# A gated delta-rule layer with FFN: features of a head pair swapped across the halves of TensorE's array, keys turned on TensorE, FFN layers and orders of all engines rearranged

### Which function is being tuned?

```
xn = layernorm(x)                              # y = x + attn(xn) + ffn(xn)
# attn: z = layernorm(xn)*w + b; q, k, v, gates a, aR per feature; beta, gamma per head
# 16 heads of 64 features; per token t, kn = k / |k|:
pred = S^T kn;  r = clip(v - pred, -1, 1)
S = a * S;   S += beta  * kn (v - S^T kn)^T;   o  = S^T q
R = aR * R;  R += gamma * kn (r - R^T kn)^T;   o += R^T q
attn = xn + o @ Wo.T
# ffn: h = silu(xn W1^T s1) * (xn W2^T s2); h = gelu(h H1^T s); h = gelu(h H2^T s); h W3^T s3
```

### What does the change do?

`after` differs in these parts:

- Keys: before, K^ of a pair was copied by DMA into two tiles of 128 rows with zeros in the other head's half (`KtD`), and a product contracted over 128 rows. Now a product contracts over the 64 rows of its head only. In the columns of Wq, Wk, Wa and WaR the two heads of a pair are swapped, so features of head h lie on partitions of half 1-h, while tokens and values of head h stay on half h. A matmul over features uses rows 1-h and columns h of the array; one over tokens uses rows h and columns h.
- Keys for the state's update: before, ScalarE scaled them (`to_end`), they went through DRAM (`keys_out`, `keys_in`) and VectorE turned them. Now TensorE multiplies them with diagonal matrices of the decays (`turn_keys`), which GpSimd makes (`to_end`), and ScalarE copies the result (`keep_keys`).
- Outputs from the state and from the chunk itself are issued inside `s_y`, `s_s`, `r_y`, `r_s`, alternating between the two kinds of matmul; `s_o` and `r_o` are gone. `s_p`'s state part moves into `s_w`.
- Level 0 of the inverses (`level0_nx`, `level0_zd`) runs by itself. The code could also weave it into `products_s` and `products_r` of another quad (their argument `m`); no call does.
- `keep_clock` and `keep_warm` are gone.
- FFN: its first two layers run at the start, in four other PSUM banks, with silu made of exp, log and exp; the third and last layers run beside quads 4 to 6.
- The norms use `bn_stats`/`bn_aggr`; ScalarE and VectorE wait for fewer buffers (`ksq`, `n2`, `Kt` x2, product tiles x4, `kendT` x3 have their own space).
- In place of `body(k)`, each engine has a written-out list of its steps.

```
-    KtD = ring("KtD", 2, NM * 96); kend, kend_in, k_dram
+    Kt = ring("Kt", 2, NM * 96); ends = sb("ends", 12 * C)

-def products(n, g):
-    need(pe, "k_spread", (n + 1) * 2 * 16)
-    pe.matmul(... [hd[h]] ..., KtD[h][:, m*96 + i*SUB : ... + C], rhs)          # 128 rows
+def products_s(n, c, m=None):
+    for j in range(4):                                                           # p, i = j // 2, j % 2
+        for h in range(2):
+            f = hd[1 - h]
+            ins = pe.matmul(... [hd[h]] ..., Kt[n % 2][f, o:o + C], rhs[f])      # 64 rows
+        if m is not None:
+            nx0_pair(m, 4 * c + j)

+def turn_keys(n, u):
+    need(pe, "ends", n + 1)
+    for j in range(6):
+        for h in range(2):
+            pe.matmul(dst[hd[h], j*C:(j+1)*C], Kt[n % 2][f, o:o + C], ends[f, (m*3 + c)*C:(m*3 + c + 1)*C])

-def keep_clock(half, cols):
-    if cols:
-        pe.matmul(IV[0:SUB, first:first + cols], ident[:, 0:SUB], cst[:, 0:cols])

 def s_y(n, c):
+    for p in range(2):
+        if c:
+            for h in range(2):
+                pe.matmul(OB[hd[h], ...], pc(Sst[c % 2], p)[f, :], kqf(n, QF_S, p, c)[f, :], ...)
+        for h in range(2):
+            pe.matmul(SB[hd[h], ...], zf(n, 0, c, p)[hd[h], :], pc(w, p)[hd[h], :], ...)

+def s_s(n, c):
+    for p in range(2):
+        if c:
+            s_out_own(n, c, p)
+        if c < 3:
+            for h in range(2):
+                pe.matmul(SB[hd[1 - h], ...], kendT[n % NKT][hd[h], o:o + C], pc(yS[c % 2], p)[hd[h], :], ...)

 # TensorE's list, its start and its end
+turn(0); turn(1); first_layer(0); beta_gamma(); first_layer(1); project_a(0); project_k(0); first_layer(2); ...
+norms(0); second_layer(0, 0); project_v(0); second_layer(0, 1); project_k(1); project_a(1); second_layer(1, 0); ...
...
+s_w(7, 3); r_y(7, 2); s_y(7, 3); r_s(7, 2); s_s(7, 3); s_p(7, 3); r_w(7, 3); r_y(7, 3); r_s(7, 3); project_out(7)
```

More of the change, by code:

```diff
@@ L68 @@
     "ld_bg": "beta's and gamma's weights and biases loaded",
-    "dve_link": "VectorE's last step of the norms", "consts_set": "VectorE's small constants",
-    "root_set": "ScalarE's first root", "stat_ready": "variances (first, second norm)", "rstd_sq": "deviations", "xn_ready": "normed rows (first, second norm)",
+    "consts_set": "VectorE's small constants",
+    "root_set": "ScalarE's first root", "stat_ready": "variances (first, second norm)", "rstd_sq": "deviations", "bn_sums": "sums of each row", "rstd": "one over the deviations", "xn_ready": "normed rows (first, second norm)",
     "xnT_ps": "norm tiles turned in PSUM", "xnT_sb": "they are in SBUF",
-    "bg_ps": "beta's and gamma's products", "bg_add": "their biases added", "bg_exp": "exp(-z) of beta and gamma", "bg_one": "plus one", "bg_ready": "beta and gamma in place", "nba": "negated decay biases",
-    "up_ps": "up and gate products of 128 hidden units", "silu_sb": "silu of the gate", "h1_sb": "hidden layer 1",
+    "bg_ps": "beta's and gamma's products", "bg_add": "their biases added", "bg_exp": "exp(-z) of beta and gamma", "bg_one": "plus one", "bg_ready": "beta and gamma in place", "nba": "negated decay biases and gate scales",
+    "up_ps": "up and gate products of 128 hidden units", "silu_e": "exp(-z) of the gate, and the log of one more (2 each)", "silu_sb": "sigmoid of the gate", "hs_sb": "silu of the gate", "h1_sb": "hidden layer 1",
     "g1_ps": "products of layer 2", "g1_sb": "their gelu", "g2_ps": "products of layer 3", "g2_sb": "their gelu",
@@ L79 @@
     "zeroed": "GpSimd's zeros", "ready": "buffers of attention hold their zeros",
-    "x_zeroed": "x_dram holds zeros",
+    "x_zeroed": "x_dram holds zeros", "rows_cleared": "the product buffer on the norms' rows holds zeros",
     "w_even": "projection weights of quads of heads 0 and 2", "w_odd": "of 1 and 3", "wo_loaded": "rows of Wo",
@@ L89 @@
     "e_rel": "decays from the anchor", "e_k": "decays to the anchor", "e_full": "decays from the chunk's begin, and of the chunk",
-    "k_spread": "K^ of each head with zeros for the other of its pair (2 DMAs)", "kdiag": "K^ of the own half", "kfar": "K^ of the first half for the second",
+    "kdiag": "K^ of the own half", "kfar": "K^ of the first half for the second",
     "kk": "k's operands", "kp": "k's operands of the predictions", "qq": "q's operands", "kf": "k against the state", "ea1": "one over S's gate", "kfull": "operands against the state",
-    "kend": "k decayed to the chunk's end", "k_out": "it is in DRAM", "k_in": "back with its halves of tokens on partitions (4 DMAs)", "kT": "turned",
+    "ends": "decays to the chunk's end as diagonal matrices", "kT_ps": "k decayed to the chunk's end, turned, in PSUM (2)", "kT": "in SBUF (2)",
     "pr_ps": "products in PSUM (6 a quad)", "pr_sb": "masked in SBUF (6 a quad)", "n_sb": "N times beta or gamma (2 a quad)",
@@ new lines, in clear_x, with load_wo, blocks_out @@
+            def clear_x():
+                sp.wait_ge(s["ready"], 1)
+                sp.dma_start(x_dram.rearrange("r e m a b -> (r e m) (a b)"), XF[:, :]).then_inc(s["x_zeroed"], 16)
+            def load_wo(g):
+                need(sp, "out_ps", g * B)
+                sp.dma_start(v3(wo[:, :], 2), woT[g * 2 * P:(g + 1) * 2 * P, :].rearrange("(p r) m -> r p m", p=2)).then_inc(s["wo_loaded"], 16)
+            def blocks_out(n, y):
+                need(sp, "n_sb", 2 * n + y + 1)
+                if y == 0:
+                    need(sp, "n_in", (n - 1) * 2 * 16)
+                for e in range(4):
+                    quad, own = slice(e * SUB, (e + 1) * SUB), slice(e % 2 * SUB, (e % 2 + 1) * SUB)
+                    src = (AS, AR)[y][n % NPR][quad, :].rearrange("p (m k t) -> p m k t", m=2 * NCH, t=C)[:, :, 0, own]
+                    sp.dma_start(n_dram[n % 2, e, y * 2 * NCH:(y + 1) * 2 * NCH].rearrange("m s t -> s m t"), src).then_inc(s["n_out"], 16)
@@ new lines, in lanes_in @@
+            def lanes_in(n):
+                need(sp, "n_out", (n + 1) * 8 * 16)
+                need(sp, "lane_step", n * LANE_STEPS)
+                half_lanes = 4 * NM
+                for j in range(2):
+                    run = slice(j * (LANE_W + BASE), j * (LANE_W + BASE) + LANE_RUN)
+                    sp.dma_start(lane_n[j * half_lanes:(j + 1) * half_lanes, 0:LANE_RUN],
+                                 n_dram[n % 2].rearrange("e m s t -> (e m) (s t)")[:, run]).then_inc(s["n_in"], 16)
@@ L318, in lanes_in @@
[L318 to L326, removed]
@@ L580, in level0_nx @@
                     need(pe, "acc_add", n - 1)
-                keep_clock(half, KEEP_L0NX[half])
-                for m, y, c, p in matrices(half):
-                    for h in range(2):
-                        ins = pe.matmul(v3(IV[hd[h], m * SUB:(m + 1) * SUB], 2), prod(n, y, c, p, 0)[hd[h], :],
-                                        v4(XF[hd[h], m * C:(m + 1) * C], 2, 2)[:, :, 0], start=True, stop=True)
-                if half:
+                    if n == 0:
+                        pe.wait_ge(s["g1_sb"], HT)
@@ L587, in level0_nx, with zd0_pair @@
+                y, c, p = j // 8, j // 2 % NCH, j % 2
+                for h in range(2):
+                    ins = pe.matmul(v3(IV[hd[h], j * SUB:(j + 1) * SUB], 2), prod(n, y, c, p, 0)[hd[h], :],
+                                    v4(XF[hd[h], j * C:(j + 1) * C], 2, 2)[:, :, 0], start=True, stop=True)
+                if j == NM - 1:
                     ins.then_inc(s["nx0"], 1)
-            def level0_zd(n, half):
-                if half == 0:
+            def zd0_pair(n, j):
+                if j == 0:
@@ L602, in level1_nx @@
-            def level1_nx(n, half):
-                if half == 0:
-                    need(pe, "xc", n + 1)
-                keep_clock(half, KEEP_L1NX[half])
-                for m, y, c, p in matrices(half):
+                for h in range(2):
+                    ins = pe.matmul(v3(IV[h * DH:h * DH + P0W, j * SUB:(j + 1) * SUB], 2), Xc[hd[h], j * P0W:(j + 1) * P0W],
+                                    v4(Zf[n % 2][hd[h], j * C:(j + 1) * C], 2, 2)[:, :, 1], start=True, stop=True)
+                if j == NM - 1:
+                    ins.then_inc(s["zd0"], 1)
@@ new lines, in products_r @@
+            def products_r(n, u, m=None):
+                free_products(n, NCH + u)
+                dst = (PR0, PR1)[u]
+                for j in range(8):
+                    c, p, i = 2 * u + j // 4, j // 2 % 2, j % 2
+                    rhs = v3(kq[:, :], 5)[:, 3:5, p * T + c * C + i * SUB:p * T + c * C + (i + 1) * SUB]
+                    for h in range(2):
+                        f = hd[1 - h]
+                        o = ((2 + p) * NCH + c) * 96 + i * SUB
+                        w = (j // 4 * 2 + p) * 2 * C
+                        ins = pe.matmul(v3(dst[hd[h], w:w + 2 * C], 2)[:, :, i * SUB:(i + 1) * SUB], Kt[n % 2][f, o:o + C], rhs[f], start=True, stop=True)
+                    if j == 7:
+                        ins.then_inc(s["pr_ps"], 1)
+                    if m is not None:
```

(66 more changed lines are left out.)

960 lines of the change are left out of this document (339 added, 621 removed).

### What does the profiler show before the change?

How to read it: one execution, slowest core, us unless ns; L and a number is a source line. 1 busy time by engine, 2 the same in 40 slices (tenths; PEclk the granted TensorE clock), 3 DMA queues, 4 the chain that set the end, 5 groups by cost and what they waited for, 6 DMA issues and landing times.

```text
span 401.0 us, 14566 instructions; the slowest of 8 cores (391.3 to 401.0 us)
## 1 busy us (share of the span) xinstructions
PE 342.3 (85%) x6290; PEld 248.8 (62%) x6290; DVE 233.7 (58%) x488; ACT 132.4 (33%) x270; POOL 164.5 (41%) x315
## 2 busy tenths in 40 slices
PE   0566574488896999999999999999999889999985
PEld 0343253265575778778877886866776446575575
DVE  4423829559588759866975976885564221333153
ACT  1235436454353335325423732630321101011100
POOL 9305308859753654581754567257100160000000
PEclk9975559579998999999999999999999969999999
DMA  7100212415423522434461253355217611100000
GB/s 194 42 23 0 39 42 68 105 33 126 107 51 97 157 58 42 123 82 94 108 146 33 38 137 70 66 148 118 55 18 168 186 23 32 55 2 3 2 15 15
DMA packets 47407, 29.23 MB, mean 73 GB/s; under 512 B 36464, under 2 KB 43248, under 8 KB 47344
## 3 DMA queue, kind: packets, MB, share of 16 engines
q1 hardware_dynamic: 46752, 28.00, 29.3%
q10 hardware_dynamic: 592, 0.30, 0.3%
HBM read 13.94 MB, written 8.06 MB: 55 GB/s over the span
## 4 chain that ended last, share of the span: by engine, by line
PE 70%; DVE 11%; issue 6%; DMA 6%; ACT 3%; SPq 2%; POOL 0%; DVEq 0%; ACTq 0%; POOLq 0%
PE bank L560 10%; PE bank L569 5%; PE bank L438 4%; PE bank L450 4%; PE bank L584 3%; PE bank L650 3%; PE bank L526 3%; DMA kend_in<-k_dram 3%; DMA KtD<-Kt 3%; PE bank L685 2%; PE bank L597 2%; PE bank L749 2%; PE bank L610 2%; PE bank L672 2%; PE bank L623 2%
## 5 line engine op out<-in xcount | busy, mean ns | idle before, releaser
L1283 POOL TENSOR_TENSOR lane_t<-lane_n,lane_x 128x15 f32<-128x15 f32 (+7 forms) x120 | 38.6, 322 | 58.2 <-DMA lane_n<-n_dram 49.3
L560 PE MATMUL bank<-kq,KtD 128*64 128x64 f32 (+1 forms) x1024 | 47.8, 247 | 10.6 <-DMA KtD<-Kt 8.3
L560 PEld LDWEIGHTS bank<-kq,KtD 128*64 128x64 f32 x1024 | 41.4, 145 | 17.5 <-issue 15.5
L1286 POOL TENSOR_TENSOR lane_x<-lane_x,lane_t 128x15 f32<-128x15 f32 (+7 forms) x120 | 38.0, 317 | 9.4
L1240 POOL TENSOR_TENSOR dk<-cum 128x512 f32<-128x512 f32 x8 | 9.6, 1196 | 69.5 <-DVE cum L969 69.5
L569 PE MATMUL bank<-cst 128*32 128x256 f32 (+2 forms) x96 | 29.7, 391 | 1.6 <-DVE Xc L1049 0.9
L1028 DVE COPY_PREDICATED AS<-cst,bank 128x384 f32<-128x384 int32 x32 | 18.5, 584 | 16.0 <-PE bank L560 16.0
L1448 ACT ACTIVATE kend<-Kt,ek 128x64 f32<-128x64 f32 x96 | 23.7, 334 | 0.0
L1256 POOL TENSOR_TENSOR KQF<-efull,kn 128x768 f32<-128x768 f32 x8 | 19.6, 2450 | 5.7 <-ACT efull L1422 5.7
L969 DVE TENSOR_TENSOR_SCAN cum<-rst,dk 128x512 f32<-128x512 f32 x16 | 19.4, 1212 | 2.4 <-ACT dk L1397 2.4
L1113 DVE TENSOR_TENSOR yS<-bank,betas 128x128 f32<-128x128 f32 x32 | 9.1, 284 | 19.7 <-PE bank L650 19.7
(11 more groups left out here) (162 smaller groups left out, 811.3 us busy)
## 6 DMA issues: line engine op xcount, KB each, us to landing
KtD<-Kt SPq DMA_DIRECT2D x16, 384.0 KB, 5.1
k_dram<-kend SPq DMA_DIRECT2D x8, 384.0 KB, 2.4
kend_in<-k_dram SPq DMA_DIRECT2D x32, 96.0 KB, 2.6
wt<-in_win SPq DMA_DIRECT2D x4, 640.0 KB, 7.3
XF<-x_dram SPq DMA_DIRECT2D x32, 64.0 KB, 2.4
lane_n<-n_dram SPq DMA_DIRECT2D x16, 124.0 KB, 3.0
x_dram<-lane_x SPq DMA_DIRECT2D x16, 124.0 KB, 2.4
n_dram<-AS SPq DMA_DIRECT2D x32, 32.0 KB, 2.2
```

The costliest lines, as they stand in the source:

```text
L560: ins = pe.matmul(v3(dst[hd[h], o:o + kinds * C], kinds)[:, :, i * SUB:(i + 1) * SUB], KtD[h][:, m * 96 + i * SUB:m * 96 + i * SUB + C], r ...
L1283: pool.tensor_tensor(tv, lane_n[:, m * SUB + m + 1:m * SUB + BASE].unsqueeze(2).to_broadcast([L, rows, m + 1]), xv[:, m, 0:m + 1].unsqueez ...
L1286: pool.tensor_tensor(xv[:, m + 1:, 0:m + 1], xv[:, m + 1:, 0:m + 1], tv, ALU.subtract).then_inc(s["lane_step"], 1)
```

### How long did it take before?

| | before |
|---|---|
| timed runs, us | 401.07, 403.83, 405.55 (median 403.83) |
| profiled execution: span of its slowest core, us | 401.0 (the other cores 391.3 to 400.2) |
| mean granted clock, cores of die 0 / die 1 | 0.930 / 0.941 |
| TensorE busy, us | 342.3 (85%), 6290 instructions |
| weight loads busy, us | 248.8 (62%) |
| VectorE busy, us | 233.7 (58%), 488 instructions |
| ScalarE busy, us | 132.4 (33%) |
| GpSimd busy, us | 164.5 (41%) |
| DMA packets | 47407, 29.23 MB |

### Faster or slower?

Run time went down by 5.7%.

The changed kernel takes 381.68 us (median of 4 runs, 377.67 to 386.42) against 404.07 us for the kernel before on the same chip: ratio 0.943, 95% interval 0.935 to 0.950, about 23 us faster. 347 us was forecast. In some executions of either kernel the cores of one die show a lower clock and the time is longer; ratios and intervals leave these out.

What follows compares the result with a forecast made beforehand. TensorE was taken to bound the kernel from about 130 us on. Terms: 403.8 - 29.7 - 4.5 (fillers) - 27 (FFN layers) - 8 (products) + 14 (turning keys) = 349; 347 us was taken, range 322 to 374.

Steps and rivals of the forecast that it cites:

- The step that failed: From about 130 us on TensorE bounds the kernel; fillers, 29.7 and 4.5 us, were taken off the time in full.
- the 30 that was forecast: Time of a four-head group after the change, about 35 us before; VectorE near 26 us of it as second limit.
- The FFN term: FFN layers one and two, 9 and 18.0 us, move into TensorE's idle time in the front: 27 us less.
- Products and keys: In the groups: products on 64 rows save 8 us in all; turning the keys on TensorE adds 14 us.
- The strongest way to the other side: Without filler, with late gaps, the clock may average 0.75 and the kernel end at 412 us; slower given 0.05.
- Its 275 us of TensorE work: In the clock rival: some 275 us of TensorE work become 367 at mean clock 0.75, plus 45 us idle.
- The floor of about 17 us a group: Last groups: solves of successive chunks start 4.3 us apart, so about 17 us minimum; said not to eat the gain.

Runs made afterwards that it cites:

- the kernel with the three cuts: Changed kernel with GpSimd's substitution cut to 4 of 15 rows, VectorE's long operations halved, half the product matmuls left out: 355.03 us, ratio 0.876.

### Why the time fell by 23 us and not by 57

**Direction right, size wrong.** The forecast was 347 us (322 to 374); 381.7 was measured, 0.943 of the time before (0.935 to 0.950).

**Main cause of the gain: the FFN's first two layers left the end of the kernel.** Leaving them out of the kernel before took it from 403 to 385.7 us (383.2 and 383.6 in its two fastest runs), all of it in the stretch after group 5's first solve (a group is four heads of one batch; there are eight). Leaving them out of the changed kernel, where they stand at the start, took 6.5 us off. So the move is worth 11 to 13 us. The second cause, about as large, is that the filler matmuls are gone (their results were never used): the kernel before without them took 394.0 us beside 402.5 (ratio 0.970), and putting the ones that keep the clock up back into the changed kernel made it 9 us slower. 11 to 13 and 9 to 12 us make 20 to 25, and 23 were measured. This sum assumes that the parts don't act on each other.

**All else in the change sums to about nothing, because two things cancel.** That is the products' 64 rows, keys turned on TensorE, no trips through DRAM for them, new orders, and outputs beside solves. With fillers and moved layers taken off by the same runs (medians of eight cores), the stretch from group 0's first solve to group 5's became about 12 us longer and the one after it about 15 us shorter. In part that is work that crossed the mark: 13 of the 32 matmuls of the FFN's third layer, 6.5 us, now run before group 5's first solve, and the last group's products, 4.1 us, left the end too. The last group alone fell from 32.4 to 25.1 us, and in the kernel before neither the fillers nor the first two layers had a part in those 32.4, which stayed with either left out. Which part of the rest of the change did this was not tested.

**The step that failed: "TensorE bounds it from 130 us on, so what comes off TensorE comes off the time".** In 165 to 200 us of the kernel before, TensorE was busy 34.75 of 35 us at full clock, and the forecast took a microsecond of filler as a microsecond of span, 34 us in all. Alone it returned 12. Between the first solves of groups 0 and 5 (171.3 us, median of the cores) the fillers held 22.6 us, and without them the stretch took 162.3: 9 us came back. Its idle time rose from 4 to 13 us, and 8.3 us of TensorE's work there ran at half clock (granted 0.5, 1.2 GHz) in place of 3.2. An engine that runs filler is busy without being the limit: the filler stood partly in gaps that the in-order handoffs leave.

**The same stretch in the changed kernel takes 176.0 us, 5 more than before.** The work did come off TensorE. Its busy time fell from 167.6 to 150.5 us, and 30.7 us of that were at half clock (3.2 before). An estimate of it in full-clock time (busy time less half of the half-clock part) is 166 us before and 135 after. That is 27 us a group, below the 30 that was forecast. But the idle time in the stretch rose from 4 to 25 us, and by the same estimate the half clock took 15 us more for the same work; for one kind, products of 96 columns took 93 ns each in a half-clock stretch (4.3 us over 46) and 52 at full clock (3.3 us over 64). Gaps and clock together are 41 us of 176. The gaps come first: in the slowest core of the changed kernel the clock fell to 0.5 five times between the two first solves, and in the 4 us ahead of each fall, still at full clock, TensorE was busy 0.5 to 2.4 us:

```profile
121.46:125.46 4.00, 1.31 (x44) 1.00 0.53 112
162.42:166.42 4.00, 2.01 (x46) 1.00 0.22 66
186.31:190.31 4.00, 2.35 (x90) 1.00 0.51 79
234.10:238.10 4.00, 1.63 (x64) 1.00 0.02 4
264.82:268.82 4.00, 0.46 (x23) 1.00 0.38 115
```

Over the stretch the mean clock was 0.99 before at 97% busy, and 0.91 after at 85%. The Trainium skill ("TensorE: Matmul & The Clock Gate", Part 1) tells of a block that sets the clock by how busy the engine has been and lets through half of its pulses or all; the trace agrees.

**Who makes the gaps.** No one of the three engines that were relieved. With GpSimd relieved of 37 us the stretch fell by 3.0 us, with VectorE relieved of 18 us by 4.8, with half of the product matmuls left out by 4.6, and with all three by 12.0. A second buffer, which took away GpSimd's 19.8 us of waiting for the turned keys, changed nothing (0.942). Fillers put back brought half-clock time down from 30.7 to 21.4 us, and the stretch rose by 7 us. What stays when each is cut is the alternation of TensorE and VectorE in the recurrences, in fixed orders, and the trips of the small inverses through DRAM; that is what is left over, not shown by a run of its own. The chain of work that ended last points at more than one engine: TensorE's share of it fell from 70% to 44%, GpSimd's rose from 0% to 18% and DMA's from 6% to 10%. The kernel before, without filler, runs the stretch in 162 us and the changed one needs 176. Part of the difference is work that is new in the stretch, turned keys (9.8 us of TensorE) and a piece of the third layer (6.5 us); but TensorE's busy time in the two is alike, 148.9 and 150.5 us, and the changed one idles 12 us more. What makes it idle there stays open: the new orders as a whole weren't undone.

**The FFN term (27 us into idle time).** The two layers were to leave the end, where TensorE bounds, and cost nothing in the front, the stretch ahead of group 0's first solve. Their TensorE time was right (26.9 us in the changed kernel), and so was the place where it is saved. Missed were that beside the last groups they cost 17 to 20 us and not 27, and that the front, though half idle, charged 6.5 us.

**Products and keys.** The products were to save 8 us on 64 rows in place of 128. They took 47.4 us after and 47.7 before: nothing. Part of that is the clock; at full clock a group's 128 product matmuls took 5.3 us (3.3 and 2.0 for the wide and the narrow half, in one stretch of the slowest core) against 5.6 before, so the rows themselves saved some 0.3 us a group and not 1. Turning the keys was put at 14 us and took 14.7.

**The strongest way to the other side, the clock.** The forecast's rival was a clock that falls to a mean of 0.75 and a time of 412 us. It was right in kind and far too large: the mean clock fell from 0.93 to 0.90, and it took a part of the gain and not the whole. Its 275 us of TensorE work don't come out of the forecast's own terms either: 342.3 busy less 34.2 of filler and 8 for the products, plus 14 for the keys, is 314, since layers that move stay work. The floor of about 17 us a group in the last groups didn't bind: the last one took 25.1 us.

### What carries over to other kernels?

A busy row that holds filler proves no bound. Take the filler out first, in thought or on the chip, and count the gaps that it covers. Where several engines run in fixed orders and hand small results to each other, price work taken from one of them at a fraction (here 0.1 to 0.4 of a microsecond for each). It returned more at the end, where long matmuls stood beside few other steps: 17 to 20 us of 27. When work leaves TensorE, add the clock to the sum: the same half-busy engine then runs its remaining work at the lower level for a part of the time.

### What did the runs show of the hardware?

**64x64 matmuls on all four quarters of the array start twice as densely.** In the kernel before, matmuls of a pair use the two quarters on one diagonal. Four instructions start every 0.12 us, 29 ns each (start, length in us):

```profile
388.21 0.28 PE L672 MATMUL bank<-AS,yS 64*64 64x64 f32 x4
388.32 0.28 PE L676 MATMUL bank<-KQF,Sst 64*64 64x64 f32 x4
388.44 0.28 PE L672 MATMUL bank<-AS,yS 64*64 64x64 f32 x4
```

In the changed kernel outputs from the state (L618) use one diagonal and solves (L621) the other, in turn:

```profile
202.57 0.23 PE L618 MATMUL bank<-KQF,Sst 64*64 64x64 f32 x2
202.59 0.22 PE L621 MATMUL bank<-wS,Zf 64*64 64x64 f32 x2
202.63 0.22 PE L618 MATMUL bank<-KQF,Sst 64*64 64x64 f32 x2
202.64 0.23 PE L621 MATMUL bank<-wS,Zf 64*64 64x64 f32 x2
202.69 0.23 PE L618 MATMUL bank<-KQF,Sst 64*64 64x64 f32 x2
```

Four instructions start every 0.06 us, 15 ns each, also at full clock. The Trainium skill ("TensorEngine Tiling (Array Packing)", Tiling Modes) says that different tiles can load weights and multiply in parallel; the trace agrees. For the 16 instructions of such a step that is 0.23 us less (an estimate: 16 times 29 less 15 ns); no run here shows what it is worth in the kernel's time.

**Halving the rows of a matmul saved next to nothing.** Products with 128 rows and 64 columns of weights took 52 ns an instruction of 96 columns at full clock (13.2 us over 256, 130 to 270 us of the kernel before). Those with 64 rows and the two heads on one diagonal took the same, 52 ns (3.3 us over 64); those of 64 columns went from 36 to 31 ns (9.2 us over 256, 2.0 over 64). The rows of the changed kernel, 132 to 166 us, clock 1.00:

```profile
L516 PE MATMUL bank<-kq,Kt 64*64 64x96 f32 x64 | 3.3, 246 | 0.0
L533 PE MATMUL bank<-kq,Kt 64*64 64x64 f32 x64 | 2.0, 218 | 0.0
```

**Less work of VectorE made GpSimd's instructions shorter.** With half of the columns of VectorE's long operations left out, the 189 instructions of GpSimd between the first solves of groups 0 and 5 (as many in both kernels) were busy 91.5 us in place of 105.6 (slowest cores; medians 92.1 and 104.9).

**The clock also has a level between its two usual ones.** With half of the products left out, the cores' mean clocks in the profiled execution were

```profile
core 3: 369.1 us, clock 0.880
core 4: 366.8 us, clock 0.813
core 5: 367.6 us, clock 0.800
...
die 0 (median of its cores): 370.9 us, clock 0.873
die 1 (median of its cores): 367.2 us, clock 0.812
```

and a stretch of 15 us of core 6 in which TensorE was busy nearly throughout stood at 0.81:

```profile
197.00:212.00 15.00, 14.33 (x416) 12.96 (x412) 14.15 (x30) 2.27 (x5) 13.13 (x27) 0.81 0.12 28
```

The Trainium skill ("TensorE: Matmul & The Clock Gate", Part 1) tells of a limiter that takes a whole die to 13/16 of the clock and depends on the data; 0.81 on one die alone agrees with it. That the data set it off here isn't shown: the other three timed executions of this kernel had no core's mean under 0.85, and the kernel with the three cuts, with the same operands left stale, none under 0.88. That die was no slower than the other, 367.2 against 370.9 us, one more sign that in the changed kernel the time doesn't hang on TensorE's rate alone.
